# Other weight pieces for VectorE around the norm ahead of a feed-forward part

**Profile.** One profiled execution on the slowest core, in us unless ns is written; L12 is line 12 of the kernel. 1 busy time (PEld: TensorE's weight loads), 2 busy tenths in 40 slices (PEclk: granted clock), 3 DMA queues, 4 the chain that ended last, 5 costly groups with the idle time before them and its releaser, 6 DMA issues.

```text
span 175.7 us, 2477 instructions; the slowest of 8 cores (170.3 to 175.7 us)
## 1 busy us (share of the span) xinstructions
PE 156.3 (89%) x800; PEld 130.8 (74%) x800; DVE 145.8 (83%) x336; ACT 120.3 (68%) x231; POOL 4.8 (3%) x12
## 2 busy tenths in 40 slices
PE   6539968998999999999999998965999999999980
PEld 6328956978898678888888886854878888888850
DVE  2278499597979999999999999988246999999944
ACT  2067697796979889898989898903246577777700
POOL 1120000000000000000000000031000000000001
PEclk9966995699999999999999999995579999999997
DMA  6799999999560666757566536896006259995001
GB/s 79 124 316 377 323 320 309 334 321 351 190 242 0 239 239 213 248 205 250 218 224 231 213 123 235 231 205 283 0 0 246 112 188 310 296 291 233 2 0 60
DMA packets 7356, 36.82 MB, mean 210 GB/s; under 512 B 944, under 2 KB 1328, under 8 KB 3888
## 3 DMA queue, kind: packets, MB, share of 16 engines
q1 hardware_dynamic: 7200, 36.54, 64.0%
q10 hardware_dynamic: 144, 0.13, 0.2%
HBM read 36.41 MB, written 0.26 MB: 209 GB/s over the span
## 4 chain that ended last, share of the span: by engine, by line
PE 56%; DVE 24%; DMA 7%; SPq 4%; issue 3%; ACT 3%; POOL 1%; DVEq 0%; ACTq 0%
DVE cut_lo L593 14%; DMA raw<-w_q 7%; PE psS L311 6%; PE psS L312 5%; PE psS L315 5%; PE psQ L315 4%; PE psQ L312 4%; PE psQ L311 4%; SPq L270 3%; ACT cut_hi L843 2%; PE psO L311 2%; PE psO L315 2%; PE psO L312 2%; PE psS L421 2%; PE psW L315 2%
## 5 line engine op out<-in xcount | busy, mean ns | idle before, releaser
L593 DVE TENSOR_TENSOR cut_lo<-raw,cut_hi 128x1024 fp32r<-128x1024 f32 (+1 forms) x72 | 81.0, 1160 | 4.6 <-ACT cut_hi L843 3.8
L843 ACT ACTIVATE cut_hi<-raw 128x1024 fp32r<-128x1024 f32 (+1 forms) x72 | 69.5, 1010 | 9.7 <-DMA raw<-w_q 9.1
L311 PE MATMUL psQ<-cut_hi,xT_hi 128*128 128x512 f32 x32 | 14.3, 448 | 4.6 <-ACT xT_hi L843 4.6
L901 ACT ACTIVATE probs<-probs,nmax 128x128 f32<-128x128 f32 (+1 forms) x32 | 14.2, 445 | 5.3 <-DVE nmax L661 5.3
L311 PE MATMUL psS<-cut_hi,xT_hi 128*128 128x512 f32 x40 | 17.4, 434 | 0.0
L312 PE MATMUL psS<-cut_lo,xT_hi 128*128 128x512 f32 x40 | 16.9, 422 | 0.0
L315 PE MATMUL psS<-cut_hi,xT_lo 128*128 128x512 f32 x40 | 16.3, 418 | 0.0
L315 PE MATMUL psQ<-cut_hi,xT_lo 128*128 128x512 f32 x32 | 13.8, 431 | 0.0
L312 PE MATMUL psQ<-cut_lo,xT_hi 128*128 128x512 f32 x32 | 13.8, 431 | 0.0
L311 PE MATMUL psW<-cut_hi,o_hi 128*128 128x512 f32 x32 | 13.1, 411 | 0.4 <-issue 0.4
L312 PE MATMUL psW<-cut_lo,o_hi 128*128 128x512 f32 x32 | 12.6, 395 | 0.0
(11 more groups left out here) (176 smaller groups left out, 336.7 us busy)
## 6 DMA issues: line engine op xcount, KB each, us to landing
raw<-w_gu SPq DMA_DIRECT2D x10, 1024.0 KB, 5.5
raw<-w_o SPq DMA_DIRECT2D x8, 1024.0 KB, 5.1
raw<-w_q SPq DMA_DIRECT2D x7, 1024.0 KB, 14.1
raw<-w_dn SPq DMA_DIRECT2D x10, 512.0 KB, 5.9
raw<-w_q SPq DMA_DIRECT2D x4, 256.0 KB, 8.2
raw<-w_lat SPq DMA_DIRECT2D x4, 256.0 KB, 10.0
raw<-w_k SPq DMA_DIRECT2D x1, 1024.0 KB, 14.2
raw<-w_v SPq DMA_DIRECT2D x1, 1024.0 KB, 17.1
```

Source lines behind the costliest of these rows:

```text
L311: nc.tensor.matmul(dst, hi_l, hi_r, start=start and n == 0, stop=False)
L593: nc.vector.tensor_tensor(piece(cut_lo, CUT_SLOTS, c, q), piece(raw, RAW_SLOTS, c, q), fp(piece(cut_hi, CUT_SLOTS, c, q)), ALU.subtract).t ...
L843: return nc.scalar.activation(dst, src, ACT.Copy)
L901: nc.scalar.activation(p, p, ACT.Exp, bias=nmax[:, i:i + 1], accum_out=rsum[:, i:i + 1]).then_inc(exp_done, 1)
```

**Starting point.**

| what | value |
|---|---|
| time, median of 3 runs (lowest to highest) | 179.56 us (174.53 to 180.45) |
| the profiled execution: its own time | 177.55 us |
| its span, slowest core (core 7) | 175.7 us |
| spans of the eight cores | 170.3 to 175.7 us |
| mean granted TensorE clock of the cores | 0.926 (core 7) to 0.967 (core 2) |
| busy: TensorE matmul, VectorE, ScalarE | 89%, 83%, 68% of the span |
| VectorE's subtractions of weight pieces | 72, 81.0 us |
| chain that ended last, by engine | PE 56%, DVE 24%, DMA 7% |

**Reference program.**

```python
x = x + _layernorm(_L0_attn_ref(_layernorm(x, axis=-1), Wq, Wk_down, Wv_down, Wk_up, Wv_up, Wo), axis=-1)
x = x + _layernorm(_L0_ffn_ref(_layernorm(x, axis=-1), gate_w, w_gate_up, w_down, shared_gu, shared_dn), axis=-1)

# in _L0_ffn_ref: 16 experts of 128, a shared one of 512, the two best experts per token
gu_s = x2 @ shared_w_gate_up.T
shared_out = silu(g_s) * u_s @ shared_w_down.T
probs = softmax(x2 @ gate_w.T, axis=-1)
topk_vals, topk_idx = top_k(probs, 2)
combine = sum(one_hot(topk_idx, 16) * (topk_vals / sum(topk_vals))[..., None], axis=1)
gu = einsum('th,eih->eti', x2, w_gate_up)
act_e = silu(g) * u
out_e = einsum('eti,ehi->eth', act_e, w_down)
return einsum('eth,te->th', out_e, combine) + shared_out
```

**Patch.** Between the end of the attention part and the first turn of the feed-forward loop VectorE subtracted 4 + 1 + 1 pieces: four ahead of the statistics of `psW`, one while the power runs, one between the normalised copy and the low parts of its transposes. Now it subtracts two ahead of the statistics, none while the power runs, the same one behind the normalised copy, and two after those low parts. The shift of `x1` moves behind the router's softmax. The sixth piece falls to the loop's first turn, where `FFN_TO_CUT` is unchanged. TensorE runs 23 pairs of dummy matmuls where it ran 21. ScalarE's order is not changed.

```diff
-WARM_START, WARM_MIDDLE = 9, 21
+WARM_START, WARM_MIDDLE = 9, 23
...
                 cut(todo - min(2, todo))
                 if i + 2 < NG:
                     q_low(i + 2)
-            cut(4)
+            cut(2)
...
             dve.wait_ge(w_mm, NG)
             stats(A, psW[:])
-            cut(1)
             dve.wait_ge(rstd_done, A + 1)
             nc.vector.scalar_tensor_tensor(out=x1[:], in0=psW[:], scalar=rstd[:, A:A + 1], in1=x_in[0][:],
                                            op0=ALU.mult, op1=ALU.add).then_inc(x1_added, 1)
             dve.wait_ge(x1_added, 1)
             stats(R, x1[:])
             nc.vector.scalar_tensor_tensor(out=shift[:, 0:1], in0=mean_var[:, A, 0:1], scalar=-1.0,
                                            in1=rstd[:, A:A + 1], op0=ALU.mult, op1=ALU.mult).then_inc(x1_added, 1)
             normalise(xn[0], x1, R, 2)
             cut(1)
             for half in range(2):
...
                 low(xT_hi_done, 3 + half, xT_lo[:, cs, 0:OWN],
                     bank_x1[half].rearrange("p (c q) -> p c q", c=2), xT_hi[:, cs, 0:OWN], xT_lo_done)
-            dve.wait_ge(x1_added, 2)
-            nc.vector.tensor_scalar(x1[:], x1[:], shift[:, 0:1], None, ALU.add).then_inc(x1_shifted, 1)
+            cut(2)
...
             route()
+            dve.wait_ge(x1_added, 2)
+            nc.vector.tensor_scalar(x1[:], x1[:], shift[:, 0:1], None, ALU.add).then_inc(x1_shifted, 1)
             for u in range(PAIRS):
                 todo = pieces_to(FFN_TO_CUT[u]) - n_cut[0]
```

**Estimate beforehand.** Where the change acts, the chain from the last projection matmul through VectorE's norms and GpSimd's powers to TensorE's transposes was taken to bound. 2.3 + 0.9 + 3.4 - 1.1 = 5.5 us off 179.56 gave 174.1 us, range 170.0 to 178.0.

**Outcome.** Change in run time: -2.8%.

The changed kernel took 171.45 us, median of 4 runs (171.09 to 174.25), beside 178.11 us of the kernel before (4 runs, 174.53 to 180.45). The ratio is 0.972 with a 95% interval of 0.966 to 0.978: faster by 2.2 to 3.4%.

What follows compares the result with a forecast made beforehand.

Steps and rivals of the forecast that it cites:

- VectorE free sooner: Ahead of the norm's statistics: two subtractions for four free VectorE at 112.47 us, just after TensorE, 2.3 us sooner.
- The power: GpSimd's power in the norm: with no subtraction beside it, 0.55 us for 1.46, 0.9 us less.
- The clock: Behind the transposes: with TensorE's idling nearly gone the clock stays up, 3.4 us gained of 4.6 us lost matmul time.
- the price of the moved pieces: Router and loop's first turn: second pair's hidden product comes late, TensorE waits about 1.1 us for it.
- The way to the other side: Inside the loop: late-freed raw buffers make the clock fall again, 183.3 us; chance of slower by over 2% 0.04.

**Why the kernel became faster, and where the prediction was off.**

Main cause: the stretch from the end of the projection to TensorE's transposes became 3.17 us shorter on every core (8.30 to 5.13), and TensorE's clock no longer fell behind it, which had cost 3.0 us on the mean of the cores. Ahead of the statistics VectorE's pieces lay on the path themselves, and beside the power they lengthened a step of it. The idling that was left ahead of the transposes cost a second time, as matmuls at half clock behind it.

**VectorE free sooner.** The forecast was that with two pieces for four ahead of the norm the statistics would start 2.3 us sooner. They did: 0.35 us behind the last projection for 2.63. In the changed kernel with the two pieces behind the low parts put back ahead of the statistics, and the gap filled with dummies, the transposes came 7.40 us behind the first dummy for 5.14, and the kernel took 173.6 us for 171.45.

**The power.** The forecast was 0.9 us for a power with no subtraction beside it. It fell from 1.46 to 0.55 us on all cores, and with one subtraction put back beside it, it was 1.46 us again and the transposes 0.90 us later. The power runs on GpSimd on operands of one number a partition; only the subtraction beside it differed. The Trainium skill, GPSIMD Engine Reference, "1. Specifications", says that GpSimd shares its SBUF interfaces with VectorE, with contention when a VectorE instruction has two SBUF inputs. The subtraction has two, `raw` and `cut_hi`; the trace agrees, with 1.46 us beside it and 0.55 without.

**The clock.** The forecast was that 23 pairs of dummies would reach the transposes, that the clock would stay up, and that this was worth 3.4 us: 4.6 us lost by about 10 us at half clock, cut down for waits for copies. The first two held, and 3.4 is near what the slowest core measured. In the kernel before, TensorE idled 3.46 us and then ran from 120 to 124 us at a granted clock of 0.50 (1.2 GHz of 2.4), with the rise at about 129; in the changed one it was at 1.00 from 104 to 160 us. With the order of before and 36 pairs of dummies for 21 alone, every core took 51.8 us from the transposes to the end for 53.0 to 55.6: 3.5 us less on the slowest, 3.0 on the mean, and 1.2 to 3.8 by core. With that spread, and a discount from 4.6 to 3.4 that no row had measured, the close figure is partly luck. The fall itself is not: in the four kernels whose dummies reach the transposes it came there on none of 32 cores, and in the two with 3.2 and 3.5 us of idling on all 16. The Trainium skill, TensorE: Matmul & The Clock Gate, "What's actually happening", calls the throttled clock the default state, which activity releases. The trace agrees as far as it goes: with 8 pairs of dummies for 23 in the changed kernel and 3.2 us of idling, the clock fell on all eight cores, and it came back while TensorE was busy.

**The step that was mis-sized: the price of the moved pieces.** The forecast took off 1.1 us, because the hidden product of the second pair of experts would come late, TensorE would wait that long for it, and VectorE, busy 9.92 of 10 us later in the loop, could not make it up. It cost 0.3 us (52.1 us from the transposes to the end, for 51.8 with the order of before and the gap filled). The product did come late. Timeline of the kernel before with 36 pairs of dummies, where the transposes start at 117.40:

```profile
126.84 0.41 DVE L790 TENSOR_TENSOR hid<-silu,psS 128x256 f32<-128x256 f32 x1
...
128.14 0.38 PE L557 MATMUL psT<-ident,hid 128*128 128x128 f32 x2
```

The changed kernel, where they start at 116.83:

```profile
121.07 0.17 DVE L760 TENSOR_REDUCE tmax<-psW 128x1 f32<-128x16 f32 x1
...
123.82 1.22 DVE L593 TENSOR_TENSOR cut_lo<-raw,cut_hi 128x1024 fp32r<-128x1024 f32 x1
...
126.24 1.22 DVE L593 TENSOR_TENSOR cut_lo<-raw,cut_hi 128x1024 fp32r<-128x1024 f32 x1
127.37 0.41 DVE L788 TENSOR_TENSOR hid<-silu,psS 128x256 f32<-128x256 f32 x1
...
127.84 0.20 PEld L557 LDWEIGHTS psT<-ident,hid 128*128 128x128 f32 x2 [0.56 <-DVE hid L788]
127.84 0.44 PE L557 MATMUL psT<-ident,hid 128*128 128x128 f32 x2
```

The product starts 10.54 us behind the transposes for 9.44, 1.1 us later. But without the moved pieces it was ready 128.14 - (126.84 + 0.41) = 0.89 us before TensorE came for it; so the transpose of it comes only 11.01 us behind for 10.74, 0.27 us later. The forecast priced the delay of a producer as that of its consumer and left out the slack between them.

The changed kernel with one of the two pieces moved from behind the low parts to beside the power, where the transposes start at 115.45, shows the same slack at work:

```profile
119.09 0.17 DVE L761 TENSOR_REDUCE tmax<-psW 128x1 f32<-128x16 f32 x1 [0.44 <-PE psW L549]
...
125.56 0.41 DVE L789 TENSOR_TENSOR hid<-silu,psS 128x256 f32<-128x256 f32 x1
...
126.19 0.38 PE L557 MATMUL psT<-ident,hid 128*128 128x128 f32 x2
```

Here the product starts 10.11 us behind the transposes, 0.67 us later than the 9.44, and its transpose still comes at 10.74. What delays the product there is the piece that moved into the loop's first turn (at 126.24 in the changed kernel), and that delay was free. VectorE's 9.92 of 10 us from 140 to 150 did not make it costly either: TensorE was busy 10.00 us of the same 10, before and after. Only the second piece behind the low parts goes past the slack: the router (`tmax`) starts 4.24 us behind the transposes with two pieces there and 3.64 with one.

**The sum.** By the runs the terms are 2.3 + 0.9 + 3.5 - 0.3 = 6.4 us on the slowest core, where 5.5 were forecast; with the mean cost of the clock, 3.0, they are 5.9, which is what the median core gained (172.5 to 166.6). The ratio of the two kernels, 2.2 to 3.4%, is 3.9 to 6.1 us of 178.11: the 5.9 lies inside, the 6.4 of the slowest core in one profiled execution just above. The forecast of 174.1 us was 2.65 too high: 1.45 of it lies in its start, the median of three runs of before (179.56), which a fourth brought to 178.11; 0.8 in the moved pieces; 0.1 in the clock. The other 0.3 us no run traces.

**The way to the other side**, a second fall of the clock in the feed-forward loop, did not come: TensorE's new wait there is the 0.3 us for the hidden product, and the clock stayed at 1.00 behind it.

**What to carry to other kernels.**

Before a norm that everything waits for, leave the vector engine only as much deferrable work as ends with the producer (here two pieces of 1.16 us for four), and keep two-input subtractions away from a tiny GpSimd step on the path. Fill TensorE's wait up to its next real matmul and measure both ends of it: filling the gap alone took the kernel from 177.8 to 174.4 us, with no work moved. Where a producer gets later, subtract the slack that its consumer had before pricing it.

**What was not expected of the hardware.**

A fall of the clock doesn't have one price. With TensorE idle for 3.46 us on all eight cores in the same execution, the rest took 53.0 and 53.1 us on two cores, 54.7 on one and 55.3 to 55.6 on five; with 3.17 us of idling, six cores took 52.7 to 53.1 and two 54.7. The length of half clock differs, and not its depth: in the kernel before it lasted 3.4 us on the first two, 6.8 on the one and 10.2 on the five. Its ends, in the kernel before, on core 1 (a long one):

```profile
115.00:116.00 1.00, 0.00 (x0) 0.00 (x0) 0.48 (x4) 0.00 (x0) 0.44 (x1) 0.68 0.83 274
125.00:126.00 1.00, 1.00 (x4) 0.76 (x4) 0.42 (x1) 1.00 (x2) 0.00 (x0) 0.70 0.00 0
```

And on core 2 (a short one):

```profile
118.00:119.00 1.00, 0.85 (x3) 0.71 (x3) 1.00 (x3) 0.47 (x2) 0.00 (x0) 0.52 0.40 115
121.00:122.00 1.00, 1.00 (x10) 1.00 (x8) 0.00 (x0) 0.00 (x0) 0.00 (x0) 0.77 0.00 0
```

The granted clock is the third number from the right. A microsecond at 0.68 was at half for 0.64 of it, so core 1 was at half clock from about 115.4 to 125.6 us, with TensorE busy without a break from 118 on, and core 2 from about 118.0 to 121.5. Whether the 0.3 us less of idling made the long falls rarer, or chance did, two profiled executions can't tell, and it stays open.
